# Later pairs normalised without DRAM, other hand-offs, and another order of products in each head

**Profile.** How to read it: one execution, slowest core, us unless ns; L and a number is a source line. 1 busy time by engine, 2 the same in 40 slices (tenths; PEclk the granted TensorE clock), 3 DMA queues, 4 the chain that set the end, 5 groups by cost and what they waited for, 6 DMA issues and landing times. The chain is left out here.

```text
span 911.3 us, 13399 instructions
## 1 busy us (share of the span) xinstructions
PE 854.2 (94%) x4707; PEld 712.9 (78%) x4707; DVE 452.8 (50%) x992; ACT 243.9 (27%) x520; POOL 297.5 (33%) x260
## 2 busy tenths in 40 slices
PE   6888999999998997997889959999999999899997
PEld 5667888888886765564547959999999999777885
DVE  5945444444445757675504672222222222267777
ACT  3333232323231375554551600000000000143221
POOL 0009732233203111325546323353443533012333
PEclk9999999999999999998989979999999999999999
DMA  8223211111100135554303311113112110000001
GB/s 340 87 104 105 72 46 47 58 46 58 46 0 3 47 75 121 105 123 106 85 26 105 93 47 45 48 46 92 46 57 81 46 58 0 1 1 0 24 24 47
DMA packets 49675, 58.29 MB, mean 64 GB/s; under 512 B 5080, under 2 KB 33760, under 8 KB 49120
## 3 DMA queue, kind: packets, MB, share of 16 engines
q1 hardware_dynamic: 47584, 57.53, 21.5%
q0 software_dynamic: 2048, 0.20, 0.2%
HBM read 42.77 MB, written 2.16 MB: 49 GB/s over the span
## 5 line engine op out<-in xcount | busy, mean ns | idle before, releaser
L1625 DVE SCALAR_TENSOR_TENSOR acc<-ps,w,acc 128x384 f32<-128x384 f32 x120 | 74.2, 618 | 174.7 <-PE ps L1266 174.7
L1266 PE MATMUL ps<-Wv_hi,head_qkT 128*128 128x384 f32 x512 | 131.7, 339 | 9.3 <-DVE acc L1630 9.3
L1266 PE MATMUL ps<-expert_hi,head_qkT 128*128 128x384 f32 x512 | 130.6, 336 | 0.0
L1266 PEld LDWEIGHTS ps<-Wv_hi,head_qkT 128*128 128x128 f32 x512 | 93.6, 190 | 9.6 <-issue 9.6
L1266 PEld LDWEIGHTS ps<-expert_hi,head_qkT 128*128 128x128 f32 x512 | 92.2, 188 | 0.0
L1266 PE MATMUL ps<-Wv_lo,head_qkT 128*128 128x384 f32 x256 | 86.6, 338 | 0.0
L1266 PE MATMUL ps<-expert_lo,head_qkT 128*128 128x384 f32 x256 | 85.6, 334 | 0.0
L1507 DVE CUSTOM_DVE_ANT_0 ps<-ps,tri 128x128 f32<-128x128 f32 (+3 forms) x128 | 62.6, 504 | 34.1 <-PE ps L1121 33.8
L1842 DVE SCALAR_TENSOR_TENSOR x<-ps,w,x 128x512 f32<-128x512 f32 x96 | 68.2, 749 | 19.6 <-PE ps L1747 19.6
L1757 ACT COPY qkT<-ps 128x512 f32<-128x512 f32 x4 | 2.2, 594 | 255.1 <-PE ps L1698 255.1
L539 ACT ACTIVATE probs<-probs,shift 128x512 f32<-128x512 f32 x32 | 23.2, 724 | 141.4 <-DVE shift L728 141.4
(11 more groups left out here) (308 smaller groups left out, 1902.6 us busy)
## 6 DMA issues: line engine op xcount, KB each, us to landing
qk<-head_qkT SPq DMA_DIRECT2D x48, 256.0 KB, 4.4
ctx_raw<-in_ctx_dram SPq DMA_DIRECT2D x10, 1024.0 KB, 5.0
expert_raw<-in_qp_dram SPq DMA_DIRECT2D x16, 256.0 KB, 2.9
expert_raw<-in_kp_dram SPq DMA_DIRECT2D x16, 256.0 KB, 3.8
expert_raw<-in_vp_dram SPq DMA_DIRECT2D x16, 256.0 KB, 4.1
expert_out_raw<-in_op_dram SPq DMA_DIRECT2D x16, 256.0 KB, 2.7
x<-in_x_dram SPq DMA_DIRECT2D x2, 1024.0 KB, 11.4
mask_rows_a<-in_mask_dram SPq DMA_DIRECT2D x2, 1024.0 KB, 14.1
```

The costliest lines, as they stand in the source:

```text
L1266: ins = pe.matmul(ps[:, YBANK[t], 0:Q3], a[:, d, tile(t)], b[j][:, d], start=i == 0, stop=i == 3 * DC - 1)
L1625: dve.scalar_tensor_tensor(out=y[:, t], in0=ps[:, YBANK[t], 0:Q3], scalar=w[:, t, bass.ds(r * 2 + (j - 2), 1)], in1=y[:, t], op0=ALU.mult, ...
```

**Old kernel.**

| what | before |
|---|---|
| median of three runs | 913.84 us |
| profiled execution, its time | 913.21 us |
| profiled execution, its span | 911.3 us |
| TensorE matmul busy | 854.2 us, 94% |
| VectorE busy | 452.8 us, 50% |
| ScalarE busy | 243.9 us, 27% |
| GpSimd busy | 297.5 us, 33% |
| mean granted TensorE clock | 0.981 |

**Reference program.**

```python
x = x + xattn(layernorm(x), ctx)      # one head, 8192 keys, mask over the keys
x = x + attn(layernorm(x))            # 16 heads of 32, latent projections, causal; below
x = x + ffn(layernorm(x))             # gate over 16 experts, expert projections, attention, output
# attn:
c_q = x @ W_dq;  Q = (c_q @ W_uq).reshape(B, S, 16, 32)
c_kv = x @ W_dkv; K, V = (c_kv @ W_uk), (c_kv @ W_uv)      # reshaped alike
attn = softmax(where(causal, Q K^T / sqrt(32), -inf))
out = (attn V).reshape(B, S, 512) @ W_o
# ffn gate: logits = normed(x) @ normed(sim) - sigmoid(gates); top-2 as fallback; w = softmax over the experts that are on
# ffn q, k, v: sum over experts e of w[:, e] * (x @ p[e])
```

**Modification.** The sums of the last four heads (`LAST` on) are inverted in place by VectorE and multiplied by GpSimd pair by pair; the other inversions come one head earlier and their normalisations one head later. GpSimd's split of an expert's weights waits for the weighted additions, no longer for the products. One logits product goes ahead of an expert tile. In each head the first row product goes ahead of the first unit, and the turn of the maxima right behind that unit.

```diff
+    LAST = NS - NS // DC
...
                 for h in range(NH):
                     load(h)
-                    if h == 11:
-                        spread(0)
-                for c in range(1, DC - 1):
-                    spread(c)
+                    if h in (10, 14):
+                        spread((h - 10) // 4)
+                spread(2)
                 sp.wait_ge(pv_ready, NS)
-                spread(DC - 1)
...
+                def normalise_pair(s):
+                    pair, b = divmod(s, B)
+                    c, at = pair // 2, slice(2 * (pair % 2) * DK, (2 * (pair % 2) + 2) * DK)
+                    pool.wait_ge(o_split, 2 * (DC - 1) + s - LAST)
+                    pool.wait_ge(o_copied, s + 1)
+                    pool.wait_ge(late_inv, s - LAST + 1)
+                    link(pool.tensor_tensor(oT[at, c, side(b)], oT[at, c, side(b)], hb[at, s % 2], ALU.mult))
+                    link(pool.tensor_copy(oThi[at, c, side(b)], oT[at, c, side(b)]))
+                    pool.tensor_tensor(oTlo[at, c, side(b)], oT[at, c, side(b)], oThi[at, c, side(b)].bitcast(F32),
+                                       ALU.subtract).then_inc(o_split, 1)
                 max_rows(0)
-                for k in range(1, NH + 3):
-                    if k < NH:
-                        max_rows(k)
-                    if k >= 3:
+                for k in range(1, NH):
+                    max_rows(k)
+                    if 3 <= k < LAST + 3:
                         sums(k - 3)
-                    if k in (9, 10, 13, 14):
-                        normalise((k - 9) // 4, (k - 9) % 4)
-                    if k >= NH + 1:
-                        normalise(2, k - NH - 1)
-                normalise(3, 0)
-                normalise(3, 1)
+                    if k in (10, 11, 14, 15):
+                        normalise((k - 10) // 4, (k - 10) % 4)
+                normalise(2, 0)
+                normalise(2, 1)
+                for s in range(LAST, NS):
+                    normalise_pair(s)
+                pool.wait_ge(o_split, 2 * (DC - 1) + NS - LAST)
...
-                        pool.wait_ge(y_ready, r * U + (j * NT - NT))
+                        pool.wait_ge(y_added, r * U + (j * NT - NT))
...
+                    rows(0)
                     units(0)
-                    rows(0)
-                    units(1)
-                    rows(1)
                     if k + 1 < NH:
                         turn_max(k + 1)
+                    rows(1)
+                    units(1)
                     values(0, 1)
...
-                for t in range(EARLY):
-                    if OUT[t] == COLSQ:
-                        pe.wait_ge(colsq_copied, 2)
-                    output(t, range(DC - 1))
-                for t in range(EARLY):
-                    output(t, (DC - 1,))
+                for some in (range(QT), range(QT, EARLY)):
+                    for t in some:
+                        if OUT[t] == COLSQ:
+                            pe.wait_ge(colsq_copied, 2)
+                        output(t, range(DC - 1))
+                    for t in some:
+                        output(t, (DC - 1,))
...
-                expert(1, 4)
                 logits(7).then_inc(logits_ready, 1)
                 pe.wait_ge(lo_ready, NT)
+                expert(1, 4)
...
-                        if u == 1 and k + 1 < NH:
+                        if u == 0 and k + 1 < NH:
                             max_high(k + 1)
...
                     row_max(h, 0)
-                    row_max(h, 1)
                     max_low(h - 1)
-                    for t in range(2, NT):
+                    for t in range(1, NT):
                         row_max(h, t)
-                        if t == 2 and h in (9, 13):
-                            invert((h - 9) // 4)
+                        if t == 2 and h in (8, 12):
+                            invert((h - 8) // 4)
+                def invert_pair(s):
+                    pair = s // B
+                    v0, l0 = 2 * (pair % 2) * DK, (2 - 2 * (pair % 2)) * DK
+                    dve.wait_ge(pv_ready, s + 1)
+                    dve.reciprocal(hb[v0:v0 + 2 * DK, s % 2], ps[l0:l0 + 2 * DK, PV + s % 2]).then_inc(late_inv, 1)
                 max_low(NH - 1)
                 invert(2)
-                invert(3)
+                for s in range(LAST, NS):
+                    invert_pair(s)
```

More of the change, by code:

```diff
@@ L882, in attention_and_experts @@
         sums_in, inv_ready, spread_in = [m.sem(f"sums_in{i}") for i in range(2)], m.sem("inv_ready"), m.sem("spread_in")
-        inv_out, inv_rows = m.sem("inv_out"), nc.dram_tensor("inv_rows", (P, P), F32).ap()
+        late_inv, inv_out, inv_rows = m.sem("late_inv"), m.sem("inv_out"), nc.dram_tensor("inv_rows", (P, P), F32).ap()
         eps_set, scale3_ready = m.sem("eps_set"), m.sem("scale3_ready")
@@ L1154, in value @@
                             pe.wait_ge(o_copied, s - 1)
-                            pe.wait_ge(l_copied, s - 1)
+                            pe.wait_ge(l_copied, min(s - 1, LAST))
+                        if s >= LAST + 2:
+                            pe.wait_ge(late_inv, s - 1 - LAST)
                     v0, l0 = 2 * (pair % 2), 2 - 2 * (pair % 2)
@@ L1232, in output @@
                     for d in chunks:
-                        pe.wait_ge(o_split, B * d + t // QT + 1)
+                        pe.wait_ge(o_split, B * d + t // QT + (3 if d == DC - 1 else 1))
                         for k, (a, b) in enumerate(halves):
@@ L1286, in _ @@
                 pe.wait_ge(o_copied, NS)
-                pe.wait_ge(l_copied, NS)
+                pe.wait_ge(late_inv, NS - LAST)
                 turn(0)
@@ L1431, in _ @@
                             outputs(k - 2)
-                        if u == 3 and k >= 2:
+                        if u == 3 and 2 <= k < LAST + 2:
                             sums(k - 2)
@@ L1437, in _ @@
                         outputs(k - 2)
-                        sums(k - 2)
                 act.wait_ge(colsq_ready, 1)
```

**Predicted.** The prediction took TensorE to bound the span, busy 94% of it, with the change acting where it is not. Terms 8 - 4 + 5.3 + 1.3 = 10.6 us, perhaps some clock besides, gave about 902 us, range 894 to 909.

**After the run.** The kernel now needs 1.2% less time.

The changed kernel takes 902.83 us (median of four runs, 901.7 to 903.88) where the kernel before takes 913.97 us (912.9 to 916.19). The ratio is 0.9875, 95% interval 0.9852 to 0.9898: 11.1 us less. The profiled execution's span is 899.8 us for 911.3, TensorE is busy 855.1 us (95%) for 854.2 (94%): the same work with less standing.

The account below looks back on a forecast made before the run.

Parts of the forecast that it names:

- The gate's size: Gate: 5.3 us from the split waiting for the first additions, plus some 1.3 us from the last logits moving ahead.
- the new wait of the split: Gate: GpSimd's split of the next weights waits for the first additions, which lie behind the gate; a gain of 5.3 us.
- the earlier logits: Before the gate: the last logits move ahead of an expert tile of about 2 us; some 1.3 us gained.
- The collision: Gate: VectorE's six steps take 7.25 us while GpSimd splits weights, and would take 1.9; a gain of 5.3 us.
- The clock's part: Gate: a shorter idle time of TensorE may save some clock; no size given.
- the new times: Head loop: inverting one head earlier and normalising one later removes GpSimd's wait for the spread; a gain of 8 us.
- the new order of row products: Head loop: the turn of the maxima waits about 0.3 us in each of 14 heads; a loss of 4 us.
- The output stage: Last four heads: pair sums skip DRAM, but GpSimd has four normalisations instead of two; taken as even.

**Why the prediction was right, and where it was not.**

The forecast of 902 us met 902.83. The main cause of the measured outcome is the gate. Before, VectorE's chain of small steps between the last logits and the expert weights took 14.82 us, because GpSimd split the next expert's weights meanwhile and four of VectorE's steps waited for its operations; TensorE stood 9.35 us. Now the chain takes 9.37 us and TensorE stands 0.36 us. Two moves act there: GpSimd's split waits for the weighted additions behind the gate, and the last logits are made ahead of an expert tile. With these two alone in the old kernel the time fell to 907.36 us for 914.94, a ratio of 0.9923 (0.9902 to 0.9945), which is 7.0 of the 11.1 us; with both undone in the changed kernel it rose to 912.48 us. That the other terms add up to what is left is partly luck, as told below.

- **The gate's size was right, the share of each move was not.** The forecast gave 5.3 us to the new wait of the split and 1.3 us to the earlier logits, and added them: 6.6 us, where the time from the first normalised tile to the end fell by 7.3. In the changed kernel, with the old wait put back alone it took 903.07 us, so no worth of the new wait can be told there; with the logits put back alone it took 908.24 us; with both put back 912.48 us. The step that failed was to take the moves as terms that add up. The logits' move ends the chain earlier and the split's start later, as the expert tile that came ahead of the logits now comes behind them, and the two pass each other by 0.9 us. It also keeps TensorE busy through the gate: without it TensorE stands 3.85 us and restarts at the lower clock (granted clock 0.50 for the next 5 us). The wait is needed only where the logits are late: there it takes the chain from 14.81 to 9.36 us, and the time falls by 4.2 us (912.48 less 908.24), at the edge of the noise, as the intervals of the two ratios just touch (0.9950 to 0.9993 and 0.9908 to 0.9954).
- **The collision was read rightly.** The forecast said that the chain would lose 5.3 us; it lost 5.45 us, and four of its steps ended together with GpSimd's operations in the kernel before and in the one that had both moves undone.
- **The clock's part was named without a size.** The rest of the program behind the gate is 1.59 us shorter. Before, TensorE restarted behind 9.35 us of standing at a granted clock of 0.50 until 541.92 us; in the changed kernel the clock stays at 1.00.
- **The head loop: both terms too large, and the errors partly cancel.** The forecast was 8 us from the new times, at which the sums are inverted one head earlier and normalised one head later, and 4 us lost to the new order of row products; the loop went from 125.44 to 120.58 us, 4.86 less. With the old times put back alone it grew by 6.9 us, 1.3 of them in first heads that the times don't touch. The row order was put at 0.3 us in a head and takes 0.13, some 2 us in all by this estimate: five heads take 34.01 us for 33.34 before, and 33.35 with the old order put back. With the old order the changed kernel took 901.81 us, which can't be told from 902.83.
- **Head loop and output products were summed as if they were independent.** With the old times put back alone the head loop took 127.49 us, but the output products shrank by 5.8 us (20.24 us), and the kernel took 902.19 us: beside the late pairs the times bring nothing that can be seen. Behind the heads GpSimd waits 5.69 us for the third spread and normalises six times more, and TensorE waits for it 4.01 us; a loop that ends 6.7 us earlier lets that row of GpSimd start only 1.6 us earlier.
- **The output stage was called even, and is so only beside the new times.** The late pairs are the last four heads, whose sums no longer go through DRAM. With them through DRAM again the kernel took 900.57 us, no loss. Beside the old times they are not even: there the output products took 20.24 us, for 25.30 in the kernel before. So new times and late pairs stand in for each other. The ratio to the kernel before is 0.9875 with both, 0.9859 without the times, 0.9836 without the pairs, and 0.9923 without both, with the old row order (the gate's moves alone); the interval of the last (0.9902 to 0.9945) lies above those of the other three. Either alone thus brings what both bring, 4.4 us of run time or more by these ratios; how much of that the row order changes was not isolated without both.

**What to carry to other kernels.**

Look in the trace for small steps of VectorE that take several times what their neighbours of the same shape take, and see whether they end together with an operation of GpSimd; move the GpSimd work out of any chain that TensorE waits for, by a later wait or by giving the chain its input earlier. Two moves against the same overlap need not add up: undo each alone, and then both, before adding up their worth. A loop made shorter in front of a stage that another engine paces gives its gain back there, so sum up the stages to the next point that all engines must pass.

**What the runs showed of the hardware.**

GpSimd took as long for 64 partitions as for 128: 1.26 to 1.30 us for a product of 512 columns, in the rows of GpSimd above (477.51 and 463.98). So four normalisations of half height cost twice the GpSimd time of two of full height. They are not the only reason that TensorE waits for GpSimd in the output products: with two of full height again it waited 4.53 us.

VectorE's reciprocal took 0.94 us for 32 x 128 and 3.36 us for 64 x 512, about 7 ns a column in both, where the gate's steps of 128 x 128 take 0.29 us; the changed kernel's timeline of VectorE:

```profile
453.79 0.94 DVE L1549 RECIPROCAL head_sums_inv<-head_sums 32x128 f32<-32x128 f32 x1 [2.63 <-DMA head_sums<-head_sum_rows]
454.76 3.36 DVE L1562 RECIPROCAL head_sum_rows<-ps 64x512 f32<-64x512 f32 x1
```

TensorE's granted clock fell to the lower of its two levels in the products ahead of the gate, with no standing of more than 0.6 us near it, and not in the kernel before. Busy time in stretches just ahead of the gate, for the kernel before, the changed one and the one with the logits put back; columns: stretch, its length, TensorE busy (instructions), granted clock, DMA share, GB/s.

```profile
516.00:520.00 4.00, 3.40 (x31) 1.00 0.01 2
```

```profile
512.00:516.00 4.00, 3.40 (x27) 0.84 0.00 0
516.00:520.00 4.00, 4.00 (x17) 0.50 0.00 0
```

```profile
516.00:520.00 4.00, 4.00 (x21) 0.71 0.00 0
```

In all three TensorE runs mostly transposes and products of 16 and 32 columns there, with tiles of 384 columns between. The order of the products is the same in the first and the third, and the clock fell in one of them alone, so the moved tile is not needed for it. It may lengthen it: the clock fell in all six kernels with the early logits, and stood at 0.50 for 6 us in the changed kernel (515 to 521 us), for 3 us in the one with the logits put back (515 to 518). The fall made the forecast of 1.3 us for the earlier logits come out as 0.26 against the kernel before, whose clock held, and as 1.8 (27.05 less 25.24) against the kernel whose clock fell too. What decides it was not tried.

A longer stand did not cost more at the restart. Behind 9.35 us of standing the clock was 0.50 from 538.68 to 541.92 us in the kernel before; behind 3.85 us, with the logits put back, it was 0.50 from 529.44 to 534.68, and the rest of the program took 374.42 us there for 373.38.

The head loop's length differs from execution to execution, most of it in its first heads, with the same code. Granted clock in that stretch, for the changed kernel and for the one with the logits put back, whose head loop has the same code:

```profile
358.00:364.00 6.00, 5.89 (x23) 0.50 0.66 134
```

```profile
358.00:364.00 6.00, 4.64 (x26) 1.00 0.80 165
```

The head loops took 120.58 and 116.79 us. Part of that came back in the output products, 25.99 and 28.60 us. What decides the clock there was not tried either.
